# The second aggregation's last 256 columns as two pieces of 128, in a two-layer graph network on 8 cores

**Trace summary.** The page is one execution under the profiler, slowest core; times in us unless marked ns, Lnnn a source line. Parts: engine busy times, 40 slices in busy tenths (PEclk is TensorE's granted clock), DMA queues, the critical chain, the costliest instruction groups (busy, mean ns, idle before and its releaser), DMA issues.

```text
span 79.6 us, 1274 instructions; the slowest of 8 cores (76.8 to 79.6 us)
## 1 busy us (share of the span) xinstructions
PE 67.9 (85%) x446; PEld 62.4 (78%) x446; DVE 54.1 (68%) x175; ACT 34.5 (43%) x74; POOL 16.1 (20%) x32
## 2 busy tenths in 40 slices
PE   4966619999999999999999999999999999996000
PEld 4945317788899999999999887878999999995000
DVE  1138058229979899999999999233349973887950
ACT  6103085389899603180173261903301182426740
POOL 3000003000006607998966300000000000000000
PEclk9999995799999999999999999999999999999975
DMA  0879799999999700000000000000000002120303
GB/s 17 252 135 84 231 423 368 319 214 216 346 331 367 304 22 4 0 0 0 8 0 0 0 0 0 0 0 0 0 8 0 4 34 98 40 92 0 132 11 125
DMA packets 3462, 8.33 MB, mean 105 GB/s; under 512 B 384, under 2 KB 1024, under 8 KB 3456
## 3 DMA queue, kind: packets, MB, share of 16 engines
q1 hardware_dynamic: 3456, 8.26, 34.1%
HBM read 7.21 MB, written 1.05 MB: 104 GB/s over the span
## 4 chain that ended last, share of the span: by engine, by line
PE 77%; DMA 10%; ACT 3%; DVE 3%; SPq 2%; issue 1%; ACTq 0%
PE banks L564 77%; DMA xt_raw<-xT 10%; DVE u L402 1%; SPq L154 1%; SPq L163 1%; DVE xt_lo L318 1%; ACT xt_hi L213 1%; ACT squares L261 1%; ACT squares L258 1%; ACT x L312 1%; DVE rs_corr L466 0%; DVE x L407 0%; ACT rs_root L251 0%; DVE rs_recip L428 0%; DVE rstd L470 0%
## 5 line engine op out<-in xcount | busy, mean ns | idle before, releaser
L564 PE MATMUL banks<-y_hi,adj_hi 128*128 128x258 f32 x64 | 18.1, 283 | 0.0
L564 PE MATMUL banks<-y_hi,adj_lo 128*128 128x258 f32 x64 | 18.0, 281 | 0.0
L564 PE MATMUL banks<-y_lo,adj_hi 128*128 128x256 f32 x64 | 18.0, 281 | 0.0
L564 PE MATMUL banks<-adj_hi,x1s_hi 128*128 128x256 f32 (+1 forms) x48 | 15.3, 319 | 0.0
L564 PE MATMUL banks<-adj_hi,x1s_lo 128*128 128x256 f32 (+1 forms) x48 | 15.3, 319 | 0.0
L564 PE MATMUL banks<-adj_lo,x1s_hi 128*128 128x256 f32 (+1 forms) x48 | 15.3, 319 | 0.0
L564 PEld LDWEIGHTS banks<-y_lo,adj_hi 128*128 128x128 f32 x64 | 12.1, 189 | 0.0
L564 PEld LDWEIGHTS banks<-y_hi,adj_hi 128*128 128x128 f32 x64 | 12.1, 189 | 0.0
L564 PEld LDWEIGHTS banks<-y_hi,adj_lo 128*128 128x128 f32 x64 | 12.1, 188 | 0.0
L564 PE MATMUL banks<-w_hi,xt_hi 128*128 128x512 f32 x16 | 7.3, 466 | 3.8 <-DVE xt_lo L318 2.3
L318 DVE TENSOR_TENSOR adj_lo<-adj_raw,adj_hi 128x1024 fp32r<-128x1024 f32 x8 | 9.7, 1234 | 1.0 <-ACT adj_hi L213 1.0
(11 more groups left out here) (71 smaller groups left out, 116.4 us busy)
## 6 DMA issues: line engine op xcount, KB each, us to landing
adj_raw<-adjT SPq DMA_DIRECT2D x8, 512.0 KB, 12.6
x_sb<-x SPq DMA_DIRECT2D x2, 512.0 KB, 15.4
xt_raw<-xT SPq DMA_DIRECT2D x3, 256.0 KB, 7.8
out<-x SPq DMA_DIRECT2D x3, 256.0 KB, 2.5
w_raw<-w SPq DMA_DIRECT2D x2, 256.0 KB, 3.8
xt_raw<-xT SPq DMA_DIRECT2D x2, 128.0 KB, 3.6
k_raw<-k SPq DMA_DIRECT2D x1, 256.0 KB, 18.8
out<-x SPq DMA_DIRECT2D x2, 128.0 KB, 2.0
```

The lines of the kernel that those rows point to most:

```text
L564: return nc.tensor.matmul(o, stationary, moving, start=start, stop=stop)
```

**Starting point.**

| | before |
|---|---|
| time, median of 3 runs | 82.36 us (81.58 to 82.54) |
| span of the profiled execution, slowest core | 79.6 us |
| spans of the 8 cores | 76.8 to 79.6 us |
| TensorE busy | 67.9 us (85%), 446 products |
| VectorE busy | 54.1 us (68%) |
| ScalarE busy | 34.5 us (43%) |
| share of TensorE in the chain that ended last | 77% |
| last product starts | about 72.6 us |
| last store issued | 76.7 us |

**Computes.**

```python
# per graph: x (1024, 256), adj (1024, 1024), f32
deg = sum(adj, -1, keepdims=True)
agg = adj @ x / maximum(deg, 1e-6)
x = layernorm(x + relu(concat([x, agg], 1) @ W.T))          # layer 0

Ah = adj + eye(1024)
dh = rsqrt(sum(Ah, -1))
x = layernorm(x + relu(dh[:, None] * (Ah @ (dh[:, None] * x)) @ kernel + bias))   # layer 1
```

**Change tried.** The last piece of 256 columns is divided into two of 128, one for each of the tiles 6 and 7. Tile 6 is projected between the two halves (f) of tile 7's gathering, and both tiles are normalised with VectorE's statistics, each alone. ScalarE's sums and the shift go. The order of the last two stores is swapped.

```diff
-        PIECES = (slice(0, NH), slice(NH, NH + NQ), slice(NH + NQ, N))
+        PIECES = (slice(0, NH), slice(NH, NH + NQ), slice(NH + NQ, N - P), slice(N - P, N))
 
         def gath_bank(piece, f):
             n = PIECES[piece].stop - PIECES[piece].start
-            return banks[:, f + (2 if piece == 1 else 0), 0:n]
+            return banks[:, f + 2 * (piece % 2), 0:n]
...
@@ TensorE, after gather(2, 1, j)
-            last_pair = range(T - 2, T)
-            pe.wait_ge(g_lo_done, 2 * FT + 1)
-            for t in last_pair:
-
-                pe.wait_ge(u1_done, t - 3)
-                project1_part(t, 0)
-            pe.wait_ge(g_hi_done, 3 * FT)
-            for t in last_pair:
-                mm(proj1_bank(t), gath_hi[:, 1, cols(t)], k_hi[:, 1])
-                mm(proj1_bank(t), gath_hi[:, 1, cols(t)], k_lo[:, 1])
+            for j in range(T):
+                gather(3, 0, j)
             pe.wait_ge(g_lo_done, 3 * FT)
-            for t in last_pair:
-                mm(proj1_bank(t), gath_lo[:, 1, cols(t)], k_hi[:, 1], stop=True).then_inc(proj1_done, 1)
+            project1(T - 2)
+            for j in range(T):
+                gather(3, 1, j)
+
+            pe.wait_ge(g_lo_done, 3 * FT + 1)
+            pe.wait_ge(u1_done, T - 4)
+            project1_part(T - 1, 0)
+            last = T - 1
+            pe.wait_ge(g_hi_done, 4 * FT)
+            mm(proj1_bank(last), gath_hi[:, 1, cols(last)], k_hi[:, 1])
+            mm(proj1_bank(last), gath_hi[:, 1, cols(last)], k_lo[:, 1])
+            pe.wait_ge(g_lo_done, 4 * FT)
+            mm(proj1_bank(last), gath_lo[:, 1, cols(last)], k_hi[:, 1], stop=True).then_inc(proj1_done, 1)
...
@@ VectorE, the end
-            stats1_of(7)
-            moments1_of(7)
-            finish_last()
+            for step in (unscaled1, residual1, stats1_of, moments1_of, rstd1_alone):
+                step(T - 2)
+            dve.wait_ge(rstd1_done, T // 2)
+            nc.vector.scalar_tensor_tensor(nb1[:, T - 2:T - 1], moments1[:, T - 2:T - 1, 0], -1.0,
+                                           rstd1[:, T - 2:T - 1], ALU.mult, ALU.mult).then_inc(nb1_done, 1)
+            lower_gath(3, 1)
+            for step in (unscaled1, residual1, stats1_of, moments1_of, rstd1_alone):
+                step(T - 1)
+            dve.wait_ge(rstd1_done, T // 2 + 1)
+            nc.vector.tensor_scalar(x1[:, T - 1], x1[:, T - 1], moments1[:, T - 1, 0:1], rstd1[:, T - 1:T],
+                                    ALU.subtract, ALU.mult).then_inc(last_scaled_dve, 1)
...
@@ ScalarE, the end
-            moments1_of(T - 2)
-            act.wait_ge(act_var_done, 1)
-            root1(3)
-            act.wait_ge(act_shift_done, 1)
-            nc.scalar.activation(x1[:, T - 2], x1[:, T - 2], ACT.Identity, bias=shift[:]).then_inc(act_centred, 1)
-            act.wait_ge(act_centred, 1)
-            act.wait_ge(rstd1_done, T // 2)
-            nc.scalar.activation(x1[:, T - 2], x1[:, T - 2], ACT.Copy,
-                                 scale=rstd1[:, T - 2:T - 1]).then_inc(last_scaled_act, 1)
+            root1_alone(T - 2)
+            round_gath(3, 1)
+            act.wait_ge(nb1_done, T // 2)
+            nc.scalar.activation(x1[:, T - 2], x1[:, T - 2], ACT.Identity, scale=rstd1[:, T - 2:T - 1],
+                                 bias=nb1[:, T - 2:T - 1]).then_inc(last_scaled_act, 1)
+            root1_alone(T - 1)
```

More of the change, by code:

```diff
@@ L89, in gnn_two_layers @@
         eps = sb("eps", [P, 1])
-        squares = sb("squares", [P, F])
-        shift_part = sb("shift_part", [P, 1])
-        shift = sb("shift", [P, 1])
         banks = ctx.enter_context(nc.psum_tensor("banks", [P, 8, 512], F32))
@@ L117, in gnn_two_layers @@
         stats1_done, moments1_done = sem("stats1_done"), sem("moments1_done")
-        var1_done, centred_done = sem("var1_done"), sem("centred_done")
+        var1_done = sem("var1_done")
         root1_done, recip1_done = sem("root1_done"), sem("recip1_done")
@@ L122, in gnn_two_layers @@
         out_ready, out_stored = sem("out_ready"), sem("out_stored")
-        act_mean_done, act_var_done, act_shift_done = sem("act_mean_done"), sem("act_var_done"), sem("act_shift_done")
-        act_centred = sem("act_centred")
         last_scaled_act, last_scaled_dve = sem("last_scaled_act"), sem("last_scaled_dve")
@@ L134, in agg_bank @@
             return banks[:, t, 0:n]
-        PIECES = (slice(0, NH), slice(NH, NH + NQ), slice(NH + NQ, N))
+        PIECES = (slice(0, NH), slice(NH, NH + NQ), slice(NH + NQ, N - P), slice(N - P, N))
         def gath_bank(piece, f):
             n = PIECES[piece].stop - PIECES[piece].start
-            return banks[:, f + (2 if piece == 1 else 0), 0:n]
+            return banks[:, f + 2 * (piece % 2), 0:n]
         def proj1_bank(t):
             return banks[:, 4 + t % 4, 0:F]
-        def moments1_count(t):
-            return min(t + 1, T - 1)
         @block.sync
@@ L181, in _ @@
                 sp.dma_start(out[:, 2 * q:2 * q + 2], x1[:, 2 * q:2 * q + 2]).then_inc(out_stored, 16)
-            for scaled, t in ((last_scaled_dve, T - 1), (last_scaled_act, T - 2)):
+            for scaled, t in ((last_scaled_act, T - 2), (last_scaled_dve, T - 1)):
                 sp.wait_ge(scaled, 1)
@@ L249, in root1, with root1_alone @@
             def root1(q):
-                act.wait_ge(moments1_done, moments1_count(2 * q + 1))
+                act.wait_ge(moments1_done, 2 * q + 2)
                 nc.scalar.activation(s1[:, 2 * q:2 * q + 2], moments1[:, 2 * q:2 * q + 2, 1], ACT.Sqrt,
                                      bias=eps[:]).then_inc(root1_done, 1)
[L254 to L262, removed]
+            def root1_alone(t):
+                act.wait_ge(moments1_done, t + 1)
+                nc.scalar.activation(s1[:, t:t + 1], moments1[:, t, 1:2], ACT.Sqrt,
+                                     bias=eps[:]).then_inc(root1_done, 1)
             def norm1(q):
@@ L300, in _ @@
             norm1(1)
+            round_gath(2, 1)
             root1(2)
-            round_gath(2, 1)
+            round_gath(3, 0)
             norm1(2)
-            moments1_of(T - 2)
-            act.wait_ge(act_var_done, 1)
-            root1(3)
-            act.wait_ge(act_shift_done, 1)
-            nc.scalar.activation(x1[:, T - 2], x1[:, T - 2], ACT.Identity, bias=shift[:]).then_inc(act_centred, 1)
-            act.wait_ge(act_centred, 1)
-            act.wait_ge(rstd1_done, T // 2)
-            nc.scalar.activation(x1[:, T - 2], x1[:, T - 2], ACT.Copy,
-                                 scale=rstd1[:, T - 2:T - 1]).then_inc(last_scaled_act, 1)
+            root1_alone(T - 2)
[4 more added lines that the diff above has]
+            root1_alone(T - 1)
         @block.vector
@@ L414, in moments1_of @@
             def moments1_of(t):
-                dve.wait_ge(stats1_done, moments1_count(t))
+                dve.wait_ge(stats1_done, t + 1)
                 nc.vector.bn_aggr(moments1[:, t], stats1[:, t]).then_inc(moments1_done, 1)
@@ L420, in value1 @@
                 at = slice(2 * q, 2 * q + 2)
-                dve.wait_ge(moments1_done, moments1_count(2 * q + 1))
+                dve.wait_ge(moments1_done, 2 * q + 2)
                 nc.vector.tensor_scalar(v1[:, at], moments1[:, at, 1], LN_EPS, -0.5,
@@ L448, in shift1 @@
                                                ALU.mult, ALU.mult).then_inc(nb1_done, 1)
[L450 to L475, removed]
@@ new lines, in rstd1_alone @@
+            def rstd1_alone(t):
+                at = slice(t, t + 1)
+                dve.wait_ge(moments1_done, t + 1)
+                nc.vector.tensor_scalar(v1[:, at], moments1[:, at, 1], LN_EPS, -0.5,
+                                        ALU.add, ALU.mult).then_inc(var1_done, 1)
+                dve.wait_ge(root1_done, t - T // 2 + 2)
+                nc.vector.reciprocal(r1[:, at], s1[:, at]).then_inc(recip1_done, 1)
+                dve.wait_ge(recip1_done, t - T // 2 + 2)
+                dve.wait_ge(var1_done, t - T // 2 + 2)
+                nc.vector.scalar_tensor_tensor(c1[:, at], r1[:, at], v1[:, at], r1[:, at],
+                                               ALU.mult, ALU.mult).then_inc(corr1_done, 1)
+                dve.wait_ge(corr1_done, t + 1)
+                nc.vector.scalar_tensor_tensor(rstd1[:, at], c1[:, at], 1.5, r1[:, at],
+                                               ALU.add, ALU.mult).then_inc(rstd1_done, 1)
@@ L539, in _ @@
             shift1(1)
-            unscaled1(4)
             lower_gath(2, 0)
-            unscaled1(5)
-            for step in (residual1, stats1_of):
+            for step in (unscaled1, residual1, stats1_of):
                 for t in range(4, 6):
                     step(t)
+            lower_gath(2, 1)
             moments1_of(4)
@@ L550, in _ @@
             correction1(2)
+            lower_gath(3, 0)
             inverse1(2)
-            lower_gath(2, 1)
             shift1(2)
-            for step in (unscaled1, residual1):
```

(7 more changed lines are left out.)

**After the run.** New time over old: 1.0491, so slower.

| | before | after |
|---|---|---|
| time, median | 82.06 us (5 runs, 81.33 to 82.54) | 86.15 us (5 runs, 85.72 to 90.92) |
| ratio | | 1.0491, 95% interval 1.0408 to 1.0575 |
| span of the profiled execution | 79.6 us | 83.8 us |
| TensorE busy, products | 67.9 us, 446 | 74.8 us, 494 |
| VectorE busy | 54.1 us | 56.4 us |

The changed kernel is 4.9% slower. (In one execution of after, cores 0 and 1 had a mean granted TensorE clock of 0.82 and 0.83, where 1.00 is full speed, and it took 90.92 us; the ratio leaves such disturbed runs out.)

The account below looks back on a forecast made before the run. TensorE was taken to bound the kernel up to the last gathering, followed by a serial tail on ScalarE and VectorE. Narrow products 5.7 us plus projection 0.7 less tail 1.5 gave 4.9 us more, 87.2 us, range 82.0 to 98.0.

Parts of the forecast that it names:

- a narrow product keeps the spacing of 0.12 us, for its load must hide behind 0.06 us: Last gathering on TensorE: 96 products of 128 columns at 0.12 us instead of 48 of 256, 5.7 us more.
- one projection more in the stream, 0.7 us: TensorE ahead of the tail: one added projection of six products, 0.7 us more.
- the tail gives 1.5 us back: ScalarE and VectorE after the last projection: one tile left instead of two, cheaper unscaling and statistics, 1.5 us saved.
- The rival on the fast side: Last gathering: spacing halves to 0.06 us, gathering unchanged, 81.6 us; chances given were within 2% 0.24, faster by over 2% 0.06.
- the upper bound: Last gathering: products of 128 columns take the 0.23 us spacing of 512 columns, 16.7 us more, 98 us.

**Why the prediction was right.**

The forecast was 87.2 us and slower; measured were 86.15 us and a ratio of 1.0491 (1.0408 to 1.0575). The main cause of the slowdown is that a product of 128 x 128 weights with 128 moving columns costs 0.11 us, nearly the 0.12 us of one with 256 moving columns, because the load of its 128 stationary columns sets the pace. Cutting the 48 products into 96 adds 4.9 us to the stream. The kernel before with nothing but this cut took 87.13 us, against 82.47 us beside it. With 64 instead of 128 stationary columns in the changed kernel, which leaves out half of the features in these pieces, the spacing of products with the same 128 moving columns fell to 0.06 us and the time to 82.65 us, while the same halving of the load in the kernel before left its products of 256 moving columns at 0.12 us.

- Step "a narrow product keeps the spacing of 0.12 us, for its load must hide behind 0.06 us": right in its mechanism, a little high in size. It is 0.11 us (in the profile of the kernel after 45 distances from 68.73 to 73.75 us, 5.02 / 45 = 0.1116), and the first product behind products of 256 columns is cheaper (0.06 us), so the gathering grew by 4.9 us and not by 5.7. This term holds most of the distance between the forecast and the result. That the size came out so near is in part luck: the forecast carried the spacing of 256 columns over and did not work out what a load costs in a stream. That spacing is set by the streaming, the new one by the load, and the two happen to lie 0.01 us apart; the load's record of 0.188 us, taken as its price, would have given 12.3 us more instead of 4.9 (96 x 0.188 - 5.7).
- The Trainium skill, "TensorE: Matmul & The Clock Gate", section on LDWEIGHTS, gives a load as columns / 1.2 ns, so by the page an estimate of 107 ns for 128 columns; the trace agrees within five per cent: under products of 128, 192 and 64 moving columns the loads set a spacing of 0.11 us.
- Step "one projection more in the stream, 0.7 us": right, 0.77 us for its six products.
- Step "the tail gives 1.5 us back": of the right size in sum, with one part not named. The chain from the last gathering to the last scaling fell by 1.2 us, mostly by the unscaling of one tile (0.49 for 0.88 us) and VectorE's statistics (0.63 us for ScalarE's 1.13). Another 0.6 us came from behind it, about 0.4 of it because one store is left to issue instead of two; the forecast had no term for that. Together 1.8 us in this pair of profiles.
- The sum with the measured terms is 4.9 + 0.8 - 1.8 = 3.9 us, and the medians differ by 4.1 us.
- The rival on the fast side, a spacing that halves with the columns and 81.6 us, did not come, for the load does not shrink with the moving columns; the upper bound, 0.23 us a product and 98 us, was far too high. When the changed kernel's two last pieces were made 192 and 64 columns wide, the spacing was 0.11 us in both at full clock, so a small width does not slow a product by itself.
- The fast rival's 81.6 us also left something out. Where the spacing was really brought to 0.06 us, by loads of half the columns, the time came to 82.65 and not 81.6 us: VectorE had not finished tile 6 when tile 7 needed it, which cost about 1.0 us in the tail.

**What to carry to other kernels.**

Before a moving operand is cut into narrower pieces, compare the streaming of a piece with the load of its stationary operand: in these runs a product cost the larger of the two, 0.11 us for the load of 128 columns in float32r, 0.12 us for the streaming of 256. That puts the width below which nothing is saved at an estimated 240 moving columns (0.1116 / 0.119 x 256); the widest piece measured below it had 192 columns and saved nothing against 128 or 64. From there down every extra product is paid in full. A piece split to overlap a tail must be weighed with twice the products, not with the same columns: here 4.9 us of gathering and 0.8 us of projection were paid in the stream for 1.8 us in the tail and behind it. And when the stream is shortened, look at the engine that ran behind it, since it decides what of the gain reaches the end.

**What was not expected of the hardware.**

With products of 64 moving columns the granted clock fell although TensorE had no idle time in its records. This is the changed kernel with its last two pieces 192 and 64 columns wide, core 6, in stretches of time: from and to in us, length, busy us of TensorE's products (PE), of its weight loads (PEld), of VectorE, ScalarE and GpSimd, granted clock, DMA share, GB/s.

```profile
66.00:70.00 4.00, 4.00 (x37) 4.00 (x37) 2.82 (x12) 1.31 (x3) 0.00 (x0) 1.00 0.25 97
70.00:74.00 4.00, 4.00 (x38) 4.00 (x38) 1.93 (x10) 0.63 (x2) 0.00 (x0) 1.00 0.10 34
74.00:78.00 4.00, 4.00 (x22) 4.00 (x21) 2.53 (x11) 1.61 (x4) 0.00 (x0) 0.52 0.17 66
```

The clock went from 1.00 to 0.50 (2.4 to 1.2 GHz) behind the first 24 products of 64 columns. The spacing of the next 24 doubled from 0.11 to 0.21 us, though the load sets it, and that of the projection's products of 256 columns went from 0.12 to 0.21 us (74.44 to 74.66): the load goes by TensorE's clock as the streaming does. Three cores fell so and had spans of 86.3 to 87.4 us, the others 81.8 to 83.2; in this execution, of 89.17 us, that is what set the time. The other executions of the kernel (median 89.07 us in all) show the same picture only in the mean clock of their slowest cores, 0.82 to 0.89. With 128 moving columns at the same spacing all eight cores of the kernel after stood at 1.00 from 64 to 76 us. The cause of the fall is open: the small number of streamed columns differs between the two kernels, but it was not tested by itself, and the other five cores went through both gatherings of 64 columns at 1.00 and 0.11 us.
